# A two-layer kernel: the first attention and the feed-forward stage in one program region

## What was changed

The attention of the first layer and the feed-forward stage share one region, so no engine waits for all the others between them; each waits on the semaphores named in `Over`. The clearing of semaphores moves to GpSimd at the start of later regions. The first chunk of tokens is loaded during the last attention unit into the shared value buffer (x0), and four accumulating transfers issued by GpSimd add the bias to it. TensorE makes the first projection group before the last sums of the attention, and the other three behind them. The low part of the attention output (yl) lies in half of the buffer y_self, which is part of const_xa, so the third residual waits for the last stores. SyncE issues the router weights and the biases before the bias bp and weight piece 2, which now wait for the last stores and the last of the four residuals. VectorE splits weight piece 1 after the layer norm in place of before the residuals.

```diff
+class Over:
+
+
+    def __init__(self, y_done, outputs, stored, denominators):
+        self.y_done, self.outputs, self.stored, self.denominators = y_done, outputs, stored, denominators
+
+    def last_output(self, eng):
+        eng.wait_ge(self.y_done, self.outputs)
+
+    def all_stored(self, eng):
+        for sem, value in self.stored:
+            eng.wait_ge(sem, value)
...
+def region(nc, block):
+
+
+    return nullcontext(block) if block else nc.Block()
...
-        yl = s.sb("yl", [P, slots, CH], F16)
+        yl = y_self.bitcast(F16).rearrange("p k (a n) -> p k a n", a=2)[:, :, 0, :] if lent else s.sb("yl", [P, slots, CH], F16)
...
+        over = Over(y_done, outs(NC - 1), [(sem, 32 * len(range(k, stores(len(units) - 1), len(stored)))) for k, sem in enumerate(stored)], None)
...
+                def load_tokens(w):
+                    wait_alone(sp, s.sp_passed, pv_done, ends[w])
+                    opening.load_tokens(sp, io)
...
-                if opening:
-                    sp.wait_ge(opening.rest_loaded, 16 * opening.REST)
-                for k, sem in enumerate(stored):
-                    sp.wait_ge(sem, 32 * len(range(k, stores(len(units) - 1), len(stored))))
+                if not opening:
+                    over.all_stored(sp)
...
-                rest()
+                over.denominators = rest
+                if not opening:
+                    rest()
...
+                if spent:
+                    nc.clear_and_free_semaphores(spent)
...
+                if opening:
+                    opening.add_bias(pool, io)
...
+                    v = outs(c) // QC
+                    if lent and not unit(c).final and v:
+                        dve.wait_ge(stored[(v - 1) % len(stored)], 32 * ((v - 1) // len(stored) + 1))
...
-                load_x(0)
-                sp.dma_start(bp[:], row_of(io["L0_xattn_bp"])).then_inc(p_loaded, 16)
                 for loaded in w_loaded:
                     sp.sem_inc(loaded, 16)
                 sp.sem_inc(y_loaded, 32)
-                load_piece(2)
+                sp.sem_inc(x_loaded, 16)
+                ended.last_output(sp)
                 for k in range(CT):
                     sp.dma_start(wr32[:, k, :], io["L0_ffn_Wr"][:, k * P:(k + 1) * P].rearrange("e p -> p e"), allow_slow_non_contiguous=True).then_inc(r_loaded, 16)
                 sp.dma_start(b1[:], io["L0_ffn_b1"][eid].rearrange("(k p) -> p k", p=P), allow_slow_non_contiguous=True).then_inc(b_loaded, 16)
                 sp.dma_start(bq[:], io["L1_xattn_bq"].rearrange("(k p) -> p k", p=P), allow_slow_non_contiguous=True).then_inc(b_loaded, 16)
                 sp.dma_start(b2[:], row_of(io["L0_ffn_b2"][eid])).then_inc(b_loaded, 16)
+                ended.all_stored(sp)
+                sp.dma_start(bp[:], row_of(io["L0_xattn_bp"])).then_inc(p_loaded, 16)
+                sp.wait_ge(free["y"], nth("y", -1, TT - 1))
+                load_piece(2)
                 for z in range(3, NW - 2):
                     load_piece(z)
...
+                pe.wait_ge(opening.wl_done, opening.PIECES)
+                pe.wait_ge(opening.rest_loaded, 16 * opening.REST)
                 for j in range(TT):
                     group(-1, "y", j, True, alone=True)
+                    if j == 0:
+                        ended.denominators()
...
+                ended.last_output(act)
+                act.wait_ge(opening.rest_loaded, 16 * opening.REST)
                 split(1)
                 root(0)
...
+                ended.last_output(pool)
                 pool.memset(key_row[:], SHIFT).then_inc(key_row_set, 1)
                 pool.wait_ge(p_loaded, 16)
-                add_bias(0)
...
-                        dve.wait_ge(xb_done, nth("y", i, j))
-                        dve.scalar_tensor_tensor(out=xa[:, j, :], in0=bank, scalar=1.0 / WS, in1=xa[:, j, :], op0=ALU.mult, op1=ALU.add).then_inc(free["y"], 1)
+                        if i >= 0:
+                            dve.wait_ge(xb_done, nth("y", i, j) - TT)
+                        elif j == 0:
+                            dve.wait_ge(opening.x_ready, 16 * TT)
+                        elif j == 2:
+                            ended.all_stored(dve)
+                        rest = (xa if i >= 0 else opening.x0)[:, j, :]
+                        dve.scalar_tensor_tensor(out=xa[:, j, :], in0=bank, scalar=1.0 / WS, in1=rest, op0=ALU.mult, op1=ALU.add).then_inc(free["y"], 1)
...
-                split(1)
+                ended.last_output(dve)
                 for j in range(TT):
                     residual(-1, j, False)
                 norm_of(xa, 0)
+                split(1)
...
+        self.x0 = v[:].rearrange("p (t a) c -> p t (a c)", t=TT)
...
+    def load_tokens(self, sp, io):
+        sp.wait_ge(self.wl_done, self.PIECES)
+        sp.dma_start(self.x0, io["x"].rearrange("b t c -> (b t) c").rearrange("(n t p) c -> n p t c", t=TT, p=P)[0]).then_inc(self.x_loaded, 16)
+
+    def add_bias(self, pool, io):
+        pool.wait_ge(self.x_loaded, 16)
+        for t in range(TT):
+            pool.dma_start(out=self.x0[:, t, :], in_=row_of(io["L0_xattn_bp"]), accum_op=ALU.add).then_inc(self.x_ready, 16)
...
+            spent = [sem for name, sem in Stage.used if name in ("ctx", "start", "tok", "exa0")]
+            joint = ExitStack()
+            block = joint.enter_context(nc.Block())
+            opening = Opening(s, memory)
+            over = attention(nc, "att0", const, scr, [(seg, n) for k, n in enumerate(order) for seg in (segments[k % 2], segments[2])], [segments[0], segments[2]], 2, 5, ((2, 3), (7, 8), (12, 13)), ((2, 3), (6, 7)),
+                      io=io, opening=opening, lent=(xa, bp), block=block, spent=spent)
         with Stage(nc, "keys1") as s:
             segments = [Segment(s, "ctx0", TC, ctx1, False, True, memory=memory)]
-            token_feed_forward(nc, io, scr, const, segments[0], xa, bp)
+            token_feed_forward(nc, io, scr, const, segments[0], xa, bp, over, opening, block)
+            joint.close()
             segments.append(Segment(s, "ctx1", TC, ctx1, False, True, segments[0]))
             product = Product(s, xa, bp)
-            exact_shifts(nc, "exa2", const, scr, [(TC, ctx1, False, 2, [(segments[0], 0)])])
+            spent = [sem for name, sem in Stage.used if name in ("att0", "keys0", "ffn")]
+            exact_shifts(nc, "exa2", const, scr, [(TC, ctx1, False, 2, [(segments[0], 0)])], spent)
             product.place(segments[0])
             attention(nc, "att1", const, scr, [(segments[(b * HG + g) % 2], g * B + b) for b in range(B) for g in range(HG)], [segments[0]], 2, 5,
                       ((2, 3), (7, 8), (12, 13)), ((2, 3), (6, 7)), (), product, io)
```

More of the change, by code:

```diff
@@ L1 @@
-from contextlib import ExitStack
+from contextlib import ExitStack, nullcontext
 import numpy as np
@@ L109, in sem @@
         handle = self.nc.alloc_semaphore(f"{self.name}_{name}")
-        self.used.append(handle)
+        self.used.append((self.name, handle))
         return handle
@@ L540, in vector, with exact_shifts @@
             dve.tensor_scalar(self.rows[:], self.turned[:], -1.0 / SHIFT, -SHIFT_MAX, ALU.mult, ALU.max).then_inc(self.rows_done, 1)
-def exact_shifts(nc, name, const, scr, sets):
+def exact_shifts(nc, name, const, scr, sets, spent=()):
     with Stage(nc, name) as s:
@@ L928, in shifts_of, with attention @@
         return self.source[3].rearrange("g b h (c n) -> (g b) c h n", n=CH)[bass.ds(n, 1)]
-def attention(nc, name, const, scr, units, loaded, slots, depth, pairs, pairs_last, spare=(), product=None, io=None, opening=None, lent=None):
+def attention(nc, name, const, scr, units, loaded, slots, depth, pairs, pairs_last, spare=(), product=None, io=None, opening=None, lent=None, block=None, spent=()):
     with Stage(nc, name) as s:
@@ L1045, in load_at @@
             return min(S, ends[p] + (LAG_LOADED_AHEAD if with_self and not seg.causal else LAG_LOADED))
+        over = Over(y_done, outs(NC - 1), [(sem, 32 * len(range(k, stores(len(units) - 1), len(stored)))) for k, sem in enumerate(stored)], None)
         def lag(short, middle, long):
             return lambda c: long if halved(c) else middle if c + 1 < NC and not unit(c).causal else short
-        with nc.Block() as block:
+        with region(nc, block) as block:
             @block.sync
@@ L1096, in _ @@
                     work.append((ends[w] + LAG_LOADED, load_opening, w))
+                    work.append((ends[-2] + LAG_LOADED, load_tokens, len(units) - 2))
                 for _, do, w in sorted(work, key=lambda x: x[0]):
                     do(w)
-                if opening:
-                    sp.wait_ge(opening.rest_loaded, 16 * opening.REST)
-                for k, sem in enumerate(stored):
-                    sp.wait_ge(sem, 32 * len(range(k, stores(len(units) - 1), len(stored))))
+                if not opening:
+                    over.all_stored(sp)
             @block.tensor
@@ L1312, in _, with token_feed_forward @@
```

(18 more changed lines are left out.)

## The program it belongs to

```python
# x: (2, 1024, 512), ctx: (2, 2048, 256), all float32
x = x + L0_xattn(layernorm(x), ctx)   # causal self attention + cross attention, 16 heads of 32,
                                      # softmax each, y = self + cross, then y @ Wp + bp
x = x + L0_ffn(layernorm(x))          # (gelu(x @ W1[7] + b1[7]) @ W2[7] + b2[7]) * softmax(x @ Wr.T)[:, 7]
x = x + L1_xattn(layernorm(x), ctx)   # cross attention
x = x + L1_ffn(layernorm(x))          # product of operands quantised to int8, with scales
```

## Baseline

| | before |
|---|---|
| median of 3 runs | 2169.79 us |
| profiled execution, its own time | 2175.53 us |
| its span in the profile | 2172.7 us |
| mean granted TensorE clock | 0.975 |
| TensorE (PE) busy | 2043.0 us, 94% |
| VectorE (DVE) busy | 1556.8 us, 72% |
| ScalarE (ACT) busy | 1392.7 us, 64% |
| GpSimd (POOL) busy | 359.8 us, 17% |

### Profiler output for the unedited kernel

One profiled execution on the slowest core, in us unless ns is written; L12 is line 12 of the kernel. 1 busy time (PEld: TensorE's weight loads), 2 busy tenths in 40 slices (PEclk: granted clock), 3 DMA queues, 4 the chain that ended last, 5 costly groups with the idle time before them and its releaser, 6 DMA issues. The chain is left out here.

```text
span 2172.7 us, 49733 instructions
## 1 busy us (share of the span) xinstructions
PE 2043.0 (94%) x21372; PEld 862.2 (40%) x21372; DVE 1556.8 (72%) x1901; ACT 1392.7 (64%) x1660; POOL 359.8 (17%) x354
## 2 busy tenths in 40 slices
PE   8998999799999999999879999999699999999986
PEld 3444444243443443433334545454233333333332
DVE  5565654599898898899945333332389999999967
ACT  3233222799989989899733313131299999999825
POOL 3242332000000000002122121211013410000004
PEclk9999999899999999999979999999899999999988
DMA  5675364628557665586243101030277877778531
GB/s 197 212 273 193 112 178 137 143 56 179 112 117 158 131 133 128 120 179 156 46 120 114 59 20 59 21 83 20 63 158 171 185 167 163 163 168 176 137 126 78
DMA packets 170841, 283.02 MB, mean 130 GB/s; under 512 B 19113, under 2 KB 121969, under 8 KB 158450
## 3 DMA queue, kind: packets, MB, share of 16 engines
q1 hardware_dynamic: 158082, 188.50, 30.7%
q0 software_dynamic: 12528, 91.23, 21.0%
HBM read 116.89 MB, written 71.50 MB: 87 GB/s over the span
## 5 line engine op out<-in xcount | busy, mean ns | idle before, releaser
L1208 ACT ACTIVATE att_pt<-att_sc 128x1024 f32<-128x1024 f32 (+1 forms) x1216 | 1094.5, 1056 | 43.9 <-PE att_sc L1126 14.2
L1251 DVE TENSOR_TENSOR att_acc<-att_acc,att_pt 128x1024 f32<-128x1024 f32 (+2 forms) x752 | 838.7, 1174 | 94.6 <-ACT att_pt L1208 72.2
L1122 PE MATMUL att_sc<-const_shared_q,const_shared_k 97*32 97x512 f16 x4096 | 284.5, 384 | 23.5 <-PEq L548 17.2
L1122 PE MATMUL att_sc<-keys_ctx_q,keys_ctx_k 97*32 97x512 f16 x4096 | 280.9, 380 | 7.3 <-ACT att_pt L1208 7.0
L1140 PE MATMUL att_po<-att_pt,const_shared_v 128*32 128x512 f32 x2048 | 265.0, 593 | 0.0
L1140 PE MATMUL att_po<-att_pt,keys_ctx_v 128*32 128x512 f32 x2048 | 264.9, 593 | 0.0
L1220 POOL DMA_DIRECT2D att_pt<-att_pt x87 | 75.6, 869 | 1028.6 <-PE att_po L1140 1028.6
L1122 PEld LDWEIGHTS att_sc<-const_shared_q,const_shared_k 97*32 97x32 f16 x4096 | 98.7, 96 | 262.8 <-issue 133.7
L1122 PEld LDWEIGHTS att_sc<-keys_ctx_q,keys_ctx_k 97*32 97x32 f16 x4096 | 99.0, 95 | 242.9 <-issue 119.0
L1251 DVE TENSOR_TENSOR att_acc<-att_pt 128x1024 f32<-128x1024 f32 (+1 forms) x96 | 108.8, 1174 | 29.1 <-ACT att_pt L1208 25.8
L1790 DVE TENSOR_TENSOR ffn_htl<-ffn_h,ffn_hth 128x512 f16<-128x512 f32 x64 | 47.6, 748 | 97.1 <-POOL ffn_hth L1719 97.1
(11 more groups left out here) (291 smaller groups left out, 2885.8 us busy)
## 6 DMA issues: line engine op xcount, KB each, us to landing
att_pt<-att_pt POOLq DMA_DIRECT2D x87, 1024.0 KB, 8.2
VC<-ctx_v SPq DMA_DIRECT2D x16, 1024.0 KB, 4.5
KH<-ctx_kh SPq DMA_DIRECT2D x16, 512.0 KB, 3.0
KL<-ctx_kl SPq DMA_DIRECT2D x16, 512.0 KB, 4.1
const_xa<-in_x_dram SPq DMA_DIRECT2D x8, 1024.0 KB, 7.3
const_shared_v<-VC SPq DMA_DIRECT2D x8, 1024.0 KB, 8.3
keys_ctx_v<-VC SPq DMA_DIRECT2D x8, 1024.0 KB, 9.0
const_shared_k<-KH SPq DMA_DIRECT2D x16, 384.0 KB, 10.7
```

The lines of the kernel that those rows point to most:

```text
L1122: mm = pe.matmul(sc[keys, 2 * (u % SLOTS) + h, cut:CH], seg.k[0:SK, kt // TT, head, kt % TT * P + band * D:kt % TT * P + (band + 1) * D], ...
L1208: act.activation(exps(i)[:, 2 * pair:2 * pair + 2, cut:CH], sc[:, 2 * (u % SLOTS):2 * (u % SLOTS) + 2, cut:CH], ACT.Exp, scale=EXP_SCALE). ...
L1251: dve.tensor_tensor(a[:, heads, cut:CH], other[:, heads, cut:CH], p[:, heads, cut:CH], ALU.add).then_inc(add_done, 1)
```

## On the chip

Change in run time: -0.6%.

| | before | after |
|---|---|---|
| median of the timed runs | 2169.79 us (2166.73 to 2171.61, 5 runs) | 2157.62 us (2155.91 to 2159.07, 5 runs) |
| ratio, with 95% interval | | 0.994 [0.9928, 0.9952] |
| profiled execution, its own time | 2175.53 us | 2158.13 us |
| its span | 2172.7 us | 2156.3 us |
| TensorE busy, share of the span | 2043.0 us, 94% | 2040.6 us, 95% |

The kernel is 12.2 us faster; 8 us were forecast. The profiled execution of the kernel before was 5.7 us over its median, so a difference of the two spans (16.4 us) overstates the gain.

The account below looks back on a forecast made before the run. TensorE, 94% busy, carries the kernel; the change shortens one of its gaps. The first transposed copy comes 14 us earlier, 9.8 us with the bias wait; less 1 and 0.8 us, the sum is 8 us: 2161.8 us, range 2158.0 to 2165.5.

Parts of the forecast that it names:

- the copy also waits for the biases: Ahead of the first transposed copy: biases, issued in 11.7 us from near 1088.2, land near 1102.5, taking back 4 us.
- The copy: First transposed copy of the feed-forward stage, at 1112.7 before: 14 us earlier, or 9.8 us with the wait for biases.
- The residuals with their statistics: Between the attention's end and the first transposed copy: the residuals end near 1094 in place of 1108.3.
- The stores: Last stores of the attention, issued 1087.8 to 1088.7: two residuals wait for them, until an estimated 1091.
- The projection group ahead of the last sums: One group, under 3.5 us, fits TensorE's 4.0 us wait for the last additions; last sums should end 0.6 us sooner.
- The 0.8 us for clearing semaphores later: Taken from the gain because more semaphores are cleared in the later region: 0.8 us.
- The 1 us for a lower clock: Taken from the gain for a lower TensorE clock after its longer idle stretch: 1 us.
- Weight piece 2: Issued near 1101, it was to have slack before the fifth hidden group, so no cost was counted.
- charged 1.8 us: Taken from the gain: 1 us for lower clock after TensorE's idle stretch and 0.8 us for clearing more semaphores.

## Review

### Why the time fell by 12 us, and why I had forecast only 8

**The main cause was seen.** Between the attention's last output and the first residual stood two walls beside each other: the landing of the stores with the meeting of all engines, behind which TensorE began the projection, and the loading of tokens and bias with the sum of the two. The change takes both away, and the distance falls from 13.47 to 0.32 us. With the region put back alone the kernel took 2168.3 us (ratio 0.9977 to the kernel before); with tokens and bias late alone it took 2174.0 us (1.0017); the full change has 0.994. With either part undone most of the gain or all of it is gone, so neither carries it alone. The second run overstates its part: from the issue of the tokens' load to the first residual it took 18.3 us, against 8.5 us in the kernel before, as the bias came by accumulating transfers beside other loads. One region with the old load and sum was not measured.

**The step that failed: "the copy also waits for the biases. Their issue ... took ... 11.7 us".** I took the duration of the issue from the kernel before and moved it to the new place. It was no property of the transfers. In the kernel before, two large loads (1 MB each) and the bias bp stood in SyncE's queue ahead of the router's rows, and the four strided issues took 8.73 us; the change puts these loads behind them, and they took 2.60 us, and all of the small loads 5.42 us. With one load of 1 MB ahead of them they took 5.82 us. With two loads of 1 MB put back ahead of them in the changed kernel they took 7.93 us, VectorE waited 5.13 us for the biases, and the first transposed copy waited for VectorE. The mis-sized term is thus the wait for the biases: it was to take back 4 us, and there was none. The copy was forecast 9.8 us earlier with this wait and 14 us without it. Counted from VectorE's last addition for the attention, it came 14.0 us earlier (31.2 us behind it before, 17.2 us after). That this meets the 14 us so closely is partly luck, as two smaller errors cancel. The residuals with their statistics ended 0.7 us sooner than forecast. And the forecast had no term for VectorE's 2.28 us split of weight piece 1, which the change had put between the layer norm and the scaling of the bias for which the copy now waits: the distance from the last statistics to the copy grew from 4.40 to 5.44 us.

The Trainium skill, "DMA: Bandwidth & Descriptors", section "Queues, rings and completion order", says that SyncE's transfers share one row of rings, and that each DMA engine takes a ring's descriptors in order. The traces agree: the later the large loads stand in SyncE's order, the sooner the small ones get through (2.60 against 7.93 us of issue, and in the median 3.0 against 6.7 us from the issue of a router row to its landing).

**The stores** were put at 1091 us. They landed 2.2 and 2.6 us after their issue, and held the third residual back by 0.14 us only (it started at 1089.47, when the second statistics had ended at 1089.33). The residuals and their statistics ended at 1092.2, not 1094; 1.1 us of this is that the whole trace runs earlier, by VectorE's last addition.

**The projection group ahead of the last sums** filled TensorE's wait as forecast: no idle time ahead of the sums, and 1.06 us for them in place of 1.70. That the sums are faster because of it is not shown: behind an open wait of 2.6 us they took 1.93 us with the sums put first in one region, but 1.06 us with two regions. With the sums put first the stretch from the last copied attention output to the first hidden output was 3.7 us longer, but the time was 2158.6 us (0.9941), which can't be told from the full change's. The worth of this step is shown in the trace alone.

**The charges.** The 0.8 us for clearing semaphores later was too much: from the feed-forward stage's last instruction of VectorE to the next attention's first table load it is 6.27 and 6.26 us before, 6.37 and 6.34 us after, so 0.1 us. The 1 us for a lower clock wasn't lost where I looked: the first hidden group ran partly at the low clock in both kernels, and its output came 5.13 us after its start before and 4.47 us after. Weight piece 2 had less slack than I thought: ScalarE waited 0.21 us for it in the first trace and 1.29 us in the second.

**Why the stretch gained more than the kernel.** From the last copied attention output to the first hidden output the changed kernel is 17.0 us shorter (45.57 to 28.59 us; 45.66 to 29.06 us in a second trace of each kernel), and the kernel only 12.2 us faster. Part of the difference is no time of the kernel at all, but comes of counting from ScalarE's copy. In the last chunk of the attention with cross keys TensorE ran partly at its low clock in the changed kernel, and ScalarE took 36.04 and 37.33 us from copy to copy, against 34.43 us in both traces of the kernel before. VectorE, which had no idle time there in the first traces, lost nothing by it: from a transpose ahead of this chunk to its last addition it took 63.24 us before and 63.25 us after, and 63.24 and 64.33 us in the second traces. Counted from the end of VectorE's last addition, the stretch fell from 41.66 to 26.34 us (41.75 to 26.65 us in the second traces), by 15.3 and 15.1 us. The 3 us between this and the 12.2 us of the medians, where I had charged 1.8 us, are as large as the scatter between two traces of one kernel (in the kernel before 2.0 us ahead of the stretch and 3.1 us behind it), and no cause is shown for them.

### What to carry to other kernels

An issue time read from a trace belongs to its place in the queue: before moving it, look at what stands ahead of it there and whether that moves too. Where two waits stand beside each other, taking away one buys little (here some 5 us with the tokens early alone) and taking away both buys all; count each alternative to its own end. A stretch of a profile should be counted from a row of the engine that has no idle time there: from ScalarE's copy the gain came out at 17.0 us, from VectorE's last addition at 15.3 us. And it should be held against the medians, which gave 12.2 us.

### What the runs showed of the hardware that was not expected

The last chunk of the attention with cross keys differed between kernels with and without the early tokens, although these are issued only at 1059.45 us, behind it. After 2.75 us of idle time TensorE went on at its high clock (eight matmuls of 128x512 float32 in 1.04 us) in both traces of the kernel before and in the one with tokens late, and at the low one of 1.2 GHz (1.94 us) in the changed kernel's, and 1.86 to 1.96 us in the three experiments with early tokens; in the changed kernel's first trace the granted clock over 10 us was 0.91, in its second trace down to 0.76. Copy to copy the chunk took 34.43 us in those three, and 36.04 to 37.33 us in all five traces of kernels with the early tokens. The split is clean, but its reason is open. For VectorE the low clock cost nothing in four of these five traces (63.25 us at most from a transpose ahead of the chunk to its last addition, as in the three at the high clock) and 1.1 us in the second of the changed kernel.

The Trainium skill, "TensorE: Matmul & The Clock Gate", Part 1, says that the gate watches activity in a rhythm of its own, not tied to the kernel, so that the number of slow matmuls differs between runs of one kernel. That fits two equal waits with two outcomes; no run here shows that it is the reason.
